# An RNN layer's first eight steps with stationary weights, in a two-layer recurrent kernel

## The chip, the cores and the metric
One core of one Trainium2 chip. The time is that of the device for one execution in microseconds (us); three runs of the kernel before were taken, and one more with a profile.

## What is computed
Batch 8, 256 time steps, width 256, all in float32. Two recurrent layers, each with a residual connection:
```python
def step(prev_h, xw):                      # layer 0, xw = x_t @ Wx + b
    next_h = jnp.tanh(prev_h @ Wh + xw)
# layer 1: z = x1_t @ Wx + b + h @ Wh; i, f, o, g = split(z)
#   c = sigmoid(f) * c + sigmoid(i) * tanh(g);  h = sigmoid(o) * tanh(c)
x = x + layer0(x, cond, ...)
x = x + layer1(x, cond, ...)
```
Both layers start from `cond`. Layer 1's input at step t needs layer 0's output at step t.

## The kernel before
The width of 256 lies on 128 partitions as four tiles of 32 lanes (`TILES`, `LANES`) in two halves (`HALVES`). Four time steps (`PHASES`) of eight batch columns make a group of 32 columns; there are 64 groups. The first layer runs eight steps (`LEAD`) ahead of the second. So the program has a part ahead of the loop, in which the first layer makes steps 0 to 7, and then TensorE's loop (`Fori`, `group`), one iteration a group: four LSTM steps (`lstm_step`, 128 pairs of weight load and matmul each), each followed by one step of the first layer (`rnn_step`) and parts of the LSTM's input product for the next group. The other engines have their instructions written out for all 256 steps. Waits are semaphores set by hand.

A float32 matmul call becomes two pairs of a weight load (LDWEIGHTS) and a MATMUL; a bfloat16 call is one pair. Each call of the helpers `turned` and `lstm_product` covers a column group of 32 of TensorE's columns, and the four column groups take turns.

The first layer's product is "turned": h is stationary (8 to 32 columns), the weights move (64 columns for each tile), and the result in PSUM `rnn_acc` has batch and time on partitions. VectorE transposes it in blocks of 32 by 32 to SBUF (`rnn_turn`, line 289), and ScalarE takes the tanh from there (`rnn_tanh`). Ahead of the loop the bias isn't in the product but comes with the tanh, as a column for each half, hence two tanh instructions a step (line 238). In the loop the bias is a product of `ones` with `b_parts`.

`b_parts` holds both layers' biases as three bfloat16 parts. VectorE scales the biases and splits them (lines 358 to 364), and SyncE's queue then moves each part to `b_parts` (line 159), behind the loads that it issued before: x of the first two groups, rnn_wx, rnn_wh, lstm_wx, x of three more groups, lstm_wh and x_mm. After these comes the rest of x. TensorE needs `b_parts` for `lstm_bias`, ahead of step 5.

VectorE also scales lstm_wx and the g blocks of lstm_wh in place (between its transposes for steps 2, 3 and 4), turns the LSTM's input sums `x_acc` to `x_sums` (line 304) behind the transpose for step 7, and copies them to `gate_acc` (lines 310 and 317). TensorE waits for these (`o_put`) and for lstm_wh_scaled, and enters the loop:
```python
            pe.wait_ge(o_put, 1)
            pe.wait_ge(lstm_wh_scaled, len(G_BLOCKS) * HALVES)
            with nc.Fori(1, T + 1, PHASES, engines=[mybir.EngineType.PE], head_slot={mybir.EngineType.PE: HEAD_SLOT}) as n:
                group(n)
```
Of the kernel before, what the change touches and what calls it, by code (L numbers as in the profile page):

```python
# [4 lines left out]
BATCH, T, D = 8, 256, 256  # L5
GATES = 4
TILES, LANES = 4, 32
HALVES = D // (TILES * LANES)
F = HALVES * LANES
PHASES = LANES // BATCH  # L10
# [8 lines left out]
G_BLOCKS = (2, 5)  # L19
# [4 lines left out]
LEAD = 2 * PHASES  # L24
# [7 lines left out]
def two_layer_program(nc, x, cond, rnn_wx_d, rnn_wh_d, rnn_b_d, lstm_wx_d, lstm_wh_d, biases_d, out):  # L32
# [6 lines left out]
    with ctx:  # L39
        def sbuf(name, shape, dtype=fp32):  # L40
            return ctx.enter_context(nc.sbuf_tensor(name, shape, dtype))
# [4 lines left out]
        def sem(name):  # L46
            return ctx.enter_context(nc.semaphore(name))
# [2 lines left out]
        rnn_wh = sbuf("rnn_wh", [128, HALVES, TILES * F])  # L50
        lstm_wx = sbuf("lstm_wx", [128, HALVES, TILES, GATES * F])
        lstm_wh = sbuf("lstm_wh", [128, HALVES, TILES, GATES * F])
        rnn_b = sbuf("rnn_b", [128, HALVES])

        biases = sbuf("biases", [TILES, BIASES])
        b_split = sbuf("b_split", [TILES, SPLITS, BIASES], bf16)
# [29 lines left out]
        tanh_c = [banks[k][:, 64:64 + BATCH] for k in range(HALVES)]  # L86
        rnn_z = sbuf("rnn_turned", [128, F])[:]

        x_loaded = sem("x_loaded")
        x_next_loaded = sem("x_next_loaded")  # L90
        x_rest_loaded = sem("x_rest_loaded")
# [12 lines left out]
        b_step = sem("b_step")  # L104
        b_parts_ready = sem("b_parts_ready")
        ones_ready = sem("ones_ready")
        bits_set = sem("bits_set")
        idle_zeroed = sem("idle_zeroed")
        c_zeroed = sem("c_zeroed")
# [28 lines left out]
        def cols(p):  # L138
            return slice(BATCH * (p % PHASES), BATCH * (p % PHASES + 1))
# [75 lines left out]

        @block.scalar
        def _(act):
            act.dma_start(cond_down[:], cond).then_inc(cond_loaded, 16)
            act.dma_start(rnn_b[:], rnn_b_d).then_inc(rnn_b_loaded, 16)
            act.dma_start(biases[:], biases_d).then_inc(biases_loaded, 16)  # L220
            act.wait_ge(cond_loaded, 16)

            act.wait_ge(rnn_h_zeroed, 1)
            nc.scalar.activation(rnn_h[:, 0, :, cols(0)], cond_down[:], COPY).then_inc(rnn_h_ready, 1)

            def rnn_tanh(s):
                p = s % PHASES

                act.wait_ge(rnn_z_turned, s + 1)
                if s >= PHASES:  # L230

                    act.wait_ge(x1_ready, min(s - PHASES + 1, T))
                z = rnn_z.rearrange("q (k c) -> q k c", c=LANES)[:, :, cols(p)]
                if s >= LEAD:
                    nc.scalar.activation(rnn_h[:, (s + 1) % PHASES, :, cols(p + 1)], z, TANH).then_inc(rnn_h_ready, 1)  # L235
                else:
                    for k in range(HALVES):
                        last = nc.scalar.activation(rnn_h[:, (s + 1) % PHASES, k, cols(p + 1)], z[:, k], TANH,  # L238
                                                    bias=rnn_b[:, k:k + 1])
                    last.then_inc(rnn_h_ready, 1)  # L240

            def gate_tanh(k, t):
                act.wait_ge(gate_sums_ready[k], t + 1)
                nc.scalar.activation(gates[k][:, 0:IFG], gate_acc[:, IFG0 + k, 0:IFG * BATCH], TANH, scale=SUM_SCALE) \  # L244
                    .then_inc(gates_ready[k], 1)

            def out_tanh(k, t):
                act.wait_ge(o_sums_ready[k], t + 1)
                return nc.scalar.activation(tanh_o[:, k], gate_acc[:, OUT0 + k, 0:BATCH], TANH, scale=SUM_SCALE)  # L249

            def c_tanh(k, t):
                act.wait_ge(c_ready[k], t + 1)
                nc.scalar.activation(tanh_c[k], new_c[k], TANH, scale=0.5).then_inc(tanh_c_ready[k], 1)  # L253

            act.wait_ge(rnn_b_loaded, 16)
            for s in range(LEAD):
                rnn_tanh(s)
            for t in range(T):
                gate_tanh(0, t)
                gate_tanh(1, t)  # L260
                out_tanh(0, t)
                c_tanh(0, t)
                out_tanh(1, t).then_inc(o_ready, 1)
                c_tanh(1, t)
                rnn_tanh(t + LEAD)

        @block.vector
        def _(dve):
# [3 lines left out]
            dve.wait_ge(ones_ready, 1)  # L272
            for n in range(SPLITS):
                nc.vector.memset(ones[LANES * n:LANES * n + 1], 1.0).then_inc(ones_ready, 1)
            for k in range(HALVES):
                nc.vector.memset(gates[k][:, IFG:], 0.0).then_inc(c_zeroed, 1)
            for r in range(RING):
# [7 lines left out]
            def rnn_turn(s):  # L285
                dve.wait_ge(rnn_z_ready, s + 1)
                if s > 0:
                    dve.wait_ge(rnn_h_ready, s + 1)
                nc.vector.transpose(rnn_z, rnn_acc[:, 0:F]).then_inc(rnn_z_turned, 1)  # L289

            def scale(w, first, end, factor, signal):
                run = w[..., LANES * first:LANES * end]
                nc.vector.tensor_scalar(run, run, factor, None, ALU.mult).then_inc(signal, 1)

            def scale_all(w, signal):
                for first, end, factor in GATE_RUNS:
                    scale(w, first, end, factor / SUM_SCALE, signal)

            def turn_x_sums(g):
                dve.wait_ge(x_acc_ready, g + 1)  # L300
                if g > 0:

                    dve.wait_ge(o_put, g * PHASES)
                nc.vector.transpose(x_sums[:], x_acc[:, 0:GATES * F]).then_inc(x_sums_ready, PHASES)  # L304
# [56 lines left out]
            for n in range(SPLITS):  # L361
                link(nc.vector.tensor_copy(b_split[:, n], biases[:]))  # L362
                if n + 1 < SPLITS:
                    link(nc.vector.tensor_tensor(biases[:], biases[:], b_split[:, n], ALU.subtract))  # L364
                if n == 0:
                    rnn_turn(0)

            for s in range(1, LEAD):
                rnn_turn(s)
                if s in (2, 3):  # L370
                    dve.wait_ge(lstm_wx_loaded, 16)
                    scale_all(lstm_wx[:, s - 2], lstm_wx_scaled)
                if s == 4:
                    dve.wait_ge(lstm_wh_loaded, 16)
                    for n in G_BLOCKS:
                        for k in range(HALVES):
                            scale(lstm_wh[:, k], n, n + 1, 2.0, lstm_wh_scaled)
                if s == LEAD - 1:
                    turn_x_sums(0)
                    dve.wait_ge(bits_set, 1)  # L380
                    put_ifg(0)
                    put_o(0)
            for t in range(T):
                if t % PHASES == PHASES - 1 and t + 1 < T:
                    turn_x_sums(t // PHASES + 1)
# [16 lines left out]
        def _(pe):  # L402
# [12 lines left out]
                    nc.tensor.matmul(acc[0:LANES, :], idle[:, 0:LANES], idle[:],  # L415
                                     start=True, stop=True, skip_group_check=True, tile_position=(0, 0))

            def rnn_input(stationary, start=True):
                for k in range(HALVES):
                    turned(rnn_acc, stationary[:, k], lambda j: rnn_wx[:, k, F * j:F * j + F],  # L420
                           start=start and k == 0)

            def rnn_bias():
                turned(rnn_acc, ones[:], lambda j: b_parts[:, j, GATES * F:], start=True)

            def rnn_step(s_reg, s, group_x=None):
                p = s % PHASES
                if group_x is not None:
                    if s > 0:
                        pe.wait_ge(rnn_z_turned, s_reg)  # L430
                    if s >= LEAD:
                        rnn_bias()
                    rnn_input(group_x, start=s < LEAD)
                pe.wait_ge(rnn_h_ready, s_reg + 1)
                for k in range(HALVES):
                    last = turned(rnn_acc, rnn_h[:, p, k, 0:BATCH * (p + 1)],
                                  lambda j: rnn_wh[:, k, F * j:F * j + F])
                last.then_inc(rnn_z_ready, 1)

            def lstm_bias():  # L440
# [65 lines left out]
            spare_bank = x_acc  # L506
            set_bits()
            keep_warm(spare_bank, 8)
            pe.wait_ge(x_loaded, 16)
            pe.wait_ge(rnn_wx_loaded, 16)  # L510
            for s in range(LEAD):
                if s == LEAD - 3:
                    pe.wait_ge(ones_ready, 1 + SPLITS)
                    pe.wait_ge(b_parts_ready, 16 * SPLITS)
                    lstm_bias()
                    pe.wait_ge(lstm_wx_scaled, len(GATE_RUNS) * HALVES)
                    pe.wait_ge(x1_ready, PHASES)
                    lstm_input(x1[:, 0], 0)
                if s == LEAD - 2:
                    lstm_input(x1[:, 0], 1).then_inc(x_acc_ready, 1)  # L520
                if s == 0:
                    rnn_input(x_down[:, 0])
                    pe.wait_ge(rnn_wh_loaded, 16)
                rnn_step(s, s, x_down[:, 1] if s == PHASES else None)
                if s < LEAD - 4:
                    keep_warm(spare_bank, 3)

            pe.wait_ge(o_put, 1)
            pe.wait_ge(lstm_wh_scaled, len(G_BLOCKS) * HALVES)
# [43 lines left out]
```

## Time and profile before
| | |
|---|---|
| runs | 502.67, 502.77, 503.63 us (median 502.77) |
| profiled execution | 503.02 us, span of the core 501.2 us |
| mean granted clock of TensorE | 0.983 |
| PE busy, weight loads busy | 471.4 us (94%), 412.3 us (82%) |
| VectorE, ScalarE busy | 386.9 us (77%), 295.2 us (59%) |
| loop's first matmul | 17.09 us into the span |

The span runs from the first to the last instruction; the execution's own time lies 1.8 us above it. PE is TensorE's matmul, PEld its weight loads, DVE VectorE, ACT ScalarE, POOL GpSimd; SPq and ACTq are the queues that issue transfers. Times within the span are microseconds from its start, and L with a number is the line of the kernel.

### The profile page before, as it was taken

The numbers are of one execution on the slowest core, as the hardware profiler recorded it, in microseconds if no ns is written. First come the engines' busy times: TensorE is split into PE (matmuls) and PEld (weight loads), VectorE is DVE, ScalarE is ACT, GpSimd is POOL, SyncE is SP. The second block draws the span as 40 slices with busy tenths as digits, with TensorE's granted clock in tenths as the row PEclk, the third lists the DMA queues.
The fourth block names the chain that finished last, engine by engine and source line by source line (L and its number), as shares of the span: only waits on it lengthen the run. The fifth ranks groups of instructions, "written<-read, shape, count | busy, mean of one in ns | idle before, by whom it ended". The sixth has DMA issues, their size and how long they took to land.

```text
span 501.2 us, 87021 instructions
## 1 busy us (share of the span) xinstructions
PE 471.4 (94%) x39640; PEld 412.3 (82%) x39640; DVE 386.9 (77%) x3180; ACT 295.2 (59%) x1810; POOL 58.6 (12%) x261
## 2 busy tenths in 40 slices
PE   7489999999999999999999999999999999999997
PEld 3378888888888888888888888888888888888886
DVE  5258888878778888887877878788778788888876
ACT  3236666666566666666666666666655666666665
POOL 2001111111111111111111111111111111111100
PEclk9759999999999999999999999999999999999999
DMA  7300000000000000000000000000000000000000
GB/s 265 125 12 9 16 18 11 14 16 17 9 17 16 9 17 17 13 13 16 16 9 17 16 9 16 16 12 13 17 14 11 17 16 10 16 17 11 13 17 11
DMA packets 29180, 11.62 MB, mean 23 GB/s; under 512 B 28208, under 2 KB 28480, under 8 KB 28736
## 3 DMA queue, kind: packets, MB, share of 16 engines
q1 hardware_dynamic: 28824, 11.06, 8.4%
q14 instruction: 54, 0.44, 0.3%
q8 instruction: 6, 0.10, 0.1%
q10 hardware_dynamic: 296, 0.01, 0.0%
HBM read 6.86 MB, written 2.10 MB: 18 GB/s over the span
## 4 chain that ended last, share of the span: by engine, by line
PE 84%; DVE 8%; issue 3%; ACT 3%; DMA 1%; SPq 0%; ACTq 0%; DVEq 0%
PE gate_acc L450 57%; PE rnn_acc L408 15%; PE x_acc L408 12%; ACT gates L244 3%; DVE terms L324 3%; DVE gate_acc L310 2%; DVE bank L329 1%; DVE lstm_h L338 1%; DMA biases<-biases_dram 1%; DMA b_parts<-b_split 1%; DVE rnn_turned L289 0%; DVE x_sums L304 0%; SPq L159 0%; DVE biases L364 0%; DVE b_split L362 0%
## 5 line engine op out<-in xcount | busy, mean ns | idle before, releaser
L450 PEld LDWEIGHTS gate_acc<-lstm_h,lstm_wh 128*32 128x32 f32 x32768 | 316.3, 111 | 70.4 <-DVE lstm_h L338 63.7
L450 PE MATMUL gate_acc<-lstm_h,lstm_wh 128*32 128x8 f32 x32768 | 337.1, 179 | 22.5 <-DVE lstm_h L338 15.6
L324 DVE SCALAR_TENSOR_TENSOR terms<-gates 128x16 f32<-128x16 f32 x512 | 89.8, 175 | 74.4 <-ACT gates L244 73.2
L244 ACT ACTIVATE gates<-gate_acc 128x24 f32<-128x24 f32 x512 | 97.9, 191 | 65.9 <-PE gate_acc L450 10.4
L235 ACT ACTIVATE rnn_h<-rnn_turned 128x16 f32<-128x16 f32 x256 | 55.4, 216 | 103.2 <-DVE rnn_turned L289 102.8
L408 PE MATMUL rnn_acc<-rnn_wh,rnn_h 128*8 128x64 f32 (+3 forms) x4224 | 112.1, 223 | 3.0 <-ACT rnn_h L238 2.9
L205 POOL TENSOR_TENSOR x<-x_down,rnn_h 128x16 f32<-128x16 f32 x256 | 57.2, 224 | 425.6 <-ACT rnn_h L235 318.7
L329 DVE SCALAR_TENSOR_TENSOR bank<-terms 128x8 f32<-128x8 f32 x512 | 89.5, 175 | 9.0
L253 ACT ACTIVATE bank<-bank 128x8 f32<-128x8 f32 x512 | 83.0, 162 | 22.0 <-DVE bank L329 2.2
L338 DVE SCALAR_TENSOR_TENSOR lstm_h<-tanh_o,bank 128x8 f32<-128x8 f32 x512 | 82.0, 160 | 16.1 <-ACT bank L253 0.2
L249 ACT ACTIVATE tanh_o<-gate_acc 128x8 f32<-128x8 f32 x512 | 89.6, 175 | 2.1 <-PE gate_acc L450 2.0
L408 PE MATMUL x_acc<-lstm_wx,x_mm 128*32 128x256 f32 x1024 | 80.5, 383 | 0.0
L408 PEld LDWEIGHTS rnn_acc<-rnn_wh,rnn_h 128*8 128x8 f32 (+3 forms) x4224 | 71.0, 100 | 5.7 <-ACT rnn_h L238 5.6
L289 DVE STREAM_TRANSPOSE rnn_turned<-rnn_acc 128x64 f32<-128x64 f32 x264 | 66.0, 250 | 5.4 <-PE rnn_acc L408 4.9
L310 DVE COPY gate_acc<-x_sums 128x48 f32<-128x48 f32 x256 | 52.3, 204 | 0.5 <-issue 0.3
L329 DVE SCALAR_TENSOR_TENSOR gates<-terms 128x8 f32<-128x8 f32 x512 | 51.8, 141 | 0.5
L317 DVE COPY gate_acc<-x_sums 128x16 f32<-128x16 f32 x256 | 45.5, 178 | 2.1 <-ACT tanh_o L249 2.0
L346 DVE SCALAR_TENSOR_TENSOR y_down<-lstm_h,x 128x16 f32<-128x16 f32 x256 | 43.4, 170 | 0.3
L304 DVE STREAM_TRANSPOSE x_sums<-x_acc 128x256 f32<-128x256 f32 x64 | 28.4, 444 | 0.5 <-issue 0.4
L408 PE MATMUL rnn_acc<-rnn_wx,x_mm 128*32 128x64 f32 x1024 | 26.8, 223 | 0.0
L408 PEld LDWEIGHTS x_acc<-lstm_wx,x_mm 128*32 128x32 f32 x1024 | 24.7, 111 | 0.3 <-DMA x_mm<-x 0.2
L408 PE MATMUL x_acc<-b_parts,ones 128*32 128x256 bf16 x260 | 19.4, 275 | 0.3 <-DMA b_parts<-b_split 0.3
(32 smaller groups left out, 72.5 us busy)
## 6 DMA issues: line engine op xcount, KB each, us to landing
x_mm<-x_dram SPq DMA_DIRECT2D x65, 32.0 KB, 1.7
x_mm<-x SPq DMA_DIRECT2D x64, 32.0 KB
y_dram<-y_down SPq DMA_DIRECT2D x64, 32.0 KB
x_down<-x_dram SPq DMA_DIRECT2D x1, 1888.0 KB, 7.8
lstm_wx<-lstm_wx_dram SPq DMA_DIRECT2D x1, 1024.0 KB, 5.4
lstm_wh<-lstm_wh_dram SPq DMA_DIRECT2D x1, 1024.0 KB, 7.9
rnn_wx<-rnn_wx_dram SPq DMA_DIRECT2D x1, 256.0 KB, 3.1
rnn_wh<-rnn_wh_dram SPq DMA_DIRECT2D x1, 256.0 KB, 3.4
```

The lines of the kernel that those rows point to most:

```text
L205: nc.gpsimd.tensor_tensor(x1[:, ring(s), :, cols(p)], x_down[:, g, :, cols(p)], rnn_h[:, (s + 1) % PHASES, :, cols(p + 1)], ALU.add).then_ ...
L235: nc.scalar.activation(rnn_h[:, (s + 1) % PHASES, :, cols(p + 1)], z, TANH).then_inc(rnn_h_ready, 1)
L244: nc.scalar.activation(gates[k][:, 0:IFG], gate_acc[:, IFG0 + k, 0:IFG * BATCH], TANH, scale=SUM_SCALE) \
L249: return nc.scalar.activation(tanh_o[:, k], gate_acc[:, OUT0 + k, 0:BATCH], TANH, scale=SUM_SCALE)
L253: nc.scalar.activation(tanh_c[k], new_c[k], TANH, scale=0.5).then_inc(tanh_c_ready[k], 1)
L289: nc.vector.transpose(rnn_z, rnn_acc[:, 0:F]).then_inc(rnn_z_turned, 1)
L310: return nc.vector.tensor_copy(gate_acc[:, IFG0:IFG0 + HALVES, 0:IFG * BATCH] .rearrange("q k (n c) -> q k n c", c=BATCH), part[:, :, :, c ...
L324: nc.vector.scalar_tensor_tensor(out=terms[k][:], in0=gates[k][:, 0:2], scalar=1.0, in1=gates[k][:, 2:4], op0=ALU.add, op1=ALU.mult).then_ ...
L329: return nc.vector.scalar_tensor_tensor(out=out, in0=terms[k][:, 1], scalar=0.5, in1=terms[k][:, 0], op0=ALU.mult, op1=ALU.add)
L338: nc.vector.scalar_tensor_tensor(out=lstm_h[:, (t + 1) % RING, k], in0=tanh_o[:, k], scalar=1.0, in1=tanh_c[k], op0=ALU.add, op1=ALU.mult) ...
L408: last = nc.tensor.matmul(acc[LANES * j:LANES * j + m, 0:moving.shape[-1]], stationary, moving, start=start, stop=True, skip_group_check=True,
L450: last = nc.tensor.matmul(gate_acc[LANES * j:LANES * j + LANES, b, BATCH * i:BATCH * i + BATCH], lstm_wh[:, k, j, LANES * n:LANES * n + LA ...
```

## The change
The first layer's eight steps ahead of the loop no longer turn. `lead_z` is a piece of a PSUM bank (128 partitions, two halves, eight steps, eight columns), laid out as h is. `lead_input` zeroes it, adds the bias of all eight steps as a product of the row `rnn_b` with a row of ones, and adds the x part of all eight steps. `lead_step` adds the product of one step, the weights stationary in blocks of 32 columns and h moving (8 columns). ScalarE takes the tanh from PSUM in one instruction. VectorE makes no transposes for these steps; `rnn_z_turned` is signalled for all eight by a memset of the SBUF tile. The scaling of lstm_wh moves behind `put_o(0)`. `keep_warm` runs once instead of three times after steps 0 to 3, `lstm_bias` and half 0 of the LSTM's input product stand behind step 4 as before (with the second half behind step 5), and rnn_b, now one row of 1 KB, is loaded first on ScalarE's queue. The loop's code is the same.
```diff
-        rnn_b = sbuf("rnn_b", [128, HALVES])
+        rnn_b = sbuf("rnn_b", [1, TILES * F])
+        ones_row = sbuf("ones_row", [1, LEAD * BATCH])
...
+        lead_z = banks[0][:, 128:128 + HALVES * LEAD * BATCH].rearrange("q (k s c) -> q k s c", k=HALVES, c=BATCH)
...
         def _(act):
+            act.dma_start(rnn_b[:], rnn_b_d).then_inc(rnn_b_loaded, 16)
             act.dma_start(cond_down[:], cond).then_inc(cond_loaded, 16)
-            act.dma_start(rnn_b[:], rnn_b_d).then_inc(rnn_b_loaded, 16)
...
-                act.wait_ge(rnn_z_turned, s + 1)
+                if s < LEAD:
+                    act.wait_ge(rnn_z_ready, s + 1)
+                    z = lead_z[:, :, s]
+                else:
+                    act.wait_ge(rnn_z_turned, s + 1)
+                    z = rnn_z.rearrange("q (k c) -> q k c", c=LANES)[:, :, cols(p)]
...
+                nc.scalar.activation(rnn_h[:, (s + 1) % PHASES, :, cols(p + 1)], z, TANH).then_inc(rnn_h_ready, 1)
...
+            nc.vector.memset(ones_row[:], 1.0).then_inc(ones_row_ready, 1)
+
+            nc.vector.memset(rnn_z, 0.0).then_inc(rnn_z_turned, LEAD)
...
-                if n == 0:
-                    rnn_turn(0)
-
-            for s in range(1, LEAD):
-                rnn_turn(s)
-                if s in (2, 3):
-                    dve.wait_ge(lstm_wx_loaded, 16)
-                    scale_all(lstm_wx[:, s - 2], lstm_wx_scaled)
-                if s == 4:
-                    dve.wait_ge(lstm_wh_loaded, 16)
-                    for n in G_BLOCKS:
-                        for k in range(HALVES):
-                            scale(lstm_wh[:, k], n, n + 1, 2.0, lstm_wh_scaled)
-                if s == LEAD - 1:
-                    turn_x_sums(0)
-                    dve.wait_ge(bits_set, 1)
-                    put_ifg(0)
-                    put_o(0)
+
+            dve.wait_ge(lstm_wx_loaded, 16)
+            for k in range(HALVES):
+                scale_all(lstm_wx[:, k], lstm_wx_scaled)
+            turn_x_sums(0)
+            dve.wait_ge(bits_set, 1)
+            put_ifg(0)
+            put_o(0)
+            dve.wait_ge(lstm_wh_loaded, 16)
+            for n in G_BLOCKS:
+                for k in range(HALVES):
+                    scale(lstm_wh[:, k], n, n + 1, 2.0, lstm_wh_scaled)
...
+            def lead_product(out, weights, moving):
+
+                for half in range(HALVES):
+                    for j in range(TILES):
+                        first = F * j + LANES * half
+                        last = nc.tensor.matmul(out[LANES * j:LANES * j + LANES, half], weights[:, first:first + LANES],
+                                                moving, start=False, stop=True, skip_group_check=True,
+                                                tile_position=(0, LANES * j))
+                return last
+
+            def lead_input():
+                for j in range(TILES):
+                    nc.tensor.matmul(lead_z[LANES * j:LANES * j + LANES].rearrange("q k s c -> q k (s c)"),
+                                     idle[:, 0:LANES],
+                                     idle[:, 0:HALVES * LEAD * BATCH].rearrange("q (k c) -> q k c", k=HALVES),
+                                     start=True, stop=True, skip_group_check=True, tile_position=(0, LANES * j))
+                lead_product(lead_z, rnn_b, ones_row[:].rearrange("q (s c) -> q s c", c=BATCH))
+                for k in range(HALVES):
+                    lead_product(lead_z.rearrange("q k (g p) c -> q k g (p c)", p=PHASES), rnn_wx[:, k],
+                                 x_down[:, 0:LEAD // PHASES, k])
+
+            def lead_step(s):
+                pe.wait_ge(rnn_h_ready, s + 1)
+                for k in range(HALVES):
+                    last = lead_product(lead_z[:, :, s], rnn_wh[:, k], rnn_h[:, s % PHASES, k, cols(s)])
+                last.then_inc(rnn_z_ready, 1)
...
+            pe.wait_ge(ones_row_ready, 1)
+            pe.wait_ge(rnn_b_loaded, 16)
             pe.wait_ge(x_loaded, 16)
             pe.wait_ge(rnn_wx_loaded, 16)
+            lead_input()
+            pe.wait_ge(rnn_wh_loaded, 16)
             for s in range(LEAD):
-                if s == LEAD - 3:
+                lead_step(s)
+                if s < PHASES:
+                    keep_warm(spare_bank, 1)
+                if s == PHASES:
                     pe.wait_ge(ones_ready, 1 + SPLITS)
                     pe.wait_ge(b_parts_ready, 16 * SPLITS)
                     lstm_bias()
                     pe.wait_ge(lstm_wx_scaled, len(GATE_RUNS) * HALVES)
                     pe.wait_ge(x1_ready, PHASES)
                     lstm_input(x1[:, 0], 0)
-                if s == LEAD - 2:
+                if s == PHASES + 1:
                     lstm_input(x1[:, 0], 1).then_inc(x_acc_ready, 1)
-                if s == 0:
-                    rnn_input(x_down[:, 0])
-                    pe.wait_ge(rnn_wh_loaded, 16)
-                rnn_step(s, s, x_down[:, 1] if s == PHASES else None)
-                if s < LEAD - 4:
-                    keep_warm(spare_bank, 3)
```

## Rows read from the trace of the kernel before
**Rows 1.** The page: span; busy us, mean ns of one, idle before.
```profile
span 501.2 us, 87021 instructions
...
L249 ACT ACTIVATE tanh_o<-gate_acc 128x8 f32<-128x8 f32 x512 | 89.6, 175 | 2.1 <-PE gate_acc L450 2.0
```
**Rows 2.** The chain of waits from 0 to 40: start, us, what.
```profile
9.02 2.60 DMA b_parts<-b_split
...
16.50 0.58 issue
17.09 1.27 PE gate_acc L450 x101
18.36 2.05 issue
...
23.07 1.36 issue
...
25.69 0.77 PE x_acc L408 x7
...
27.27 0.60 issue
...
30.70 1.03 issue
...
33.68 1.79 PE gate_acc L450 x128
...
37.51 0.43 PE x_acc L408 x8
```
**Rows 3.** Windows between the holes: us, busy and count of each engine, clock.
```profile
0.00:16.90 16.90, 11.05 (x216) 5.14 (x216) 8.47 (x47) 5.44 (x18) 3.53 (x13) 1.00 0.79 283
16.90:20.40 3.50, 1.27 (x127) 1.21 (x128) 0.74 (x6) 0.67 (x4) 0.00 (x0) 0.72 0.08 16
20.40:24.40 4.00, 2.61 (x126) 2.34 (x125) 1.05 (x8) 0.65 (x4) 0.22 (x1) 0.50 0.06 12
```
**Rows 4.** DMA queues in 0.1 us from 9.9, 17.7 and 22.0: packets, MB, share.
```profile
q8 instruction: 1, 0.02, 54.9%
...
q8 instruction: 1, 0.02, 65.9%
...
q8 instruction: 1, 0.02, 62.6%
```
**Rows 5.** Timeline from 0 to 13: start, us, engine, line, what, idle before.
```profile
4.41 0.55 PEld L408 LDWEIGHTS rnn_acc<-rnn_wx,x_down 128*32 128x32 f32 x16 [0.44 <-issue]
...
8.43 0.42 PE L408 MATMUL rnn_acc<-rnn_wh,rnn_h 128*24 128x64 f32 x16 [0.33 <-ACT rnn_h L238]
...
8.92 0.25 DVE L289 STREAM_TRANSPOSE rnn_turned<-rnn_acc 128x64 f32<-128x64 f32 x1 [1.07 <-PE rnn_acc L408]
...
9.20 0.49 ACT L238 ACTIVATE rnn_h<-rnn_turned,rnn_b 128x8 f32<-128x8 f32 x2 [0.83 <-DVE rnn_turned L289]
...
9.74 0.27 PEld L408 LDWEIGHTS rnn_acc<-rnn_wh,rnn_h 128*32 128x32 f32 x16 [0.76 <-ACT rnn_h L238]
```
**Rows 6.** Timeline of a step of the loop at full clock.
```profile
103.69 1.22 PEld L450 LDWEIGHTS gate_acc<-lstm_h,lstm_wh 128*32 128x32 f32 x128 [0.30 <-DVE lstm_h L338]
```
**Rows 7.** Windows around the clock's fall and after its return, columns as in rows 3.
```profile
18.40:18.60 0.20, 0.00 (x0) 0.00 (x0) 0.20 (x3) 0.20 (x2) 0.00 (x0) 0.64 0.00 0
...
35.60:500.00 464.40, 446.93 (x38676) 394.95 (x38664) 371.44 (x3081) 284.45 (x1760) 54.20 (x244) 1.00 0.06 14
```
**Rows 8.** Transfers issued from 0 to 20: KB, us from issue to landing.
```profile
x_mm<-x_dram SPq DMA_DIRECT2D x1, 32.0 KB, 7.6
...
rnn_b<-rnn_b_dram ACTq DMA_DIRECT2D x1, 1.0 KB, 3.3
```
**Rows 9.** Timeline of VectorE from 11 to 17, columns as in rows 5.
```profile
11.73 0.59 DVE L293 TENSOR_SCALAR lstm_wh<-lstm_wh 128x128 f32<-128x128 f32 x4
...
15.69 0.41 DVE L304 STREAM_TRANSPOSE x_sums<-x_acc 128x256 f32<-128x256 f32 x1
...
16.32 0.17 DVE L317 COPY gate_acc<-x_sums 128x16 f32<-128x16 f32 x1
```

More of the change, by code:

```diff
@@ L106, in two_layer_program @@
         ones_ready = sem("ones_ready")
+        ones_row_ready = sem("ones_row_ready")
         bits_set = sem("bits_set")
@@ L227, in rnn_tanh @@
                 p = s % PHASES
-                act.wait_ge(rnn_z_turned, s + 1)
+                if s < LEAD:
[4 more added lines that the diff above has]
+                    z = rnn_z.rearrange("q (k c) -> q k c", c=LANES)[:, :, cols(p)]
                 if s >= PHASES:
                     act.wait_ge(x1_ready, min(s - PHASES + 1, T))
[L233 to L236, printed above, removed]
-                    for k in range(HALVES):
-                        last = nc.scalar.activation(rnn_h[:, (s + 1) % PHASES, k, cols(p + 1)], z[:, k], TANH,
-                                                    bias=rnn_b[:, k:k + 1])
-                    last.then_inc(rnn_h_ready, 1)
+                nc.scalar.activation(rnn_h[:, (s + 1) % PHASES, :, cols(p + 1)], z, TANH).then_inc(rnn_h_ready, 1)
             def gate_tanh(k, t):
@@ L253, in c_tanh @@
                 nc.scalar.activation(tanh_c[k], new_c[k], TANH, scale=0.5).then_inc(tanh_c_ready[k], 1)
-            act.wait_ge(rnn_b_loaded, 16)
             for s in range(LEAD):
@@ L364, in _ @@
                     link(nc.vector.tensor_tensor(biases[:], biases[:], b_split[:, n], ALU.subtract))
-                if n == 0:
-                    rnn_turn(0)
-            for s in range(1, LEAD):
-                rnn_turn(s)
-                if s in (2, 3):
-                    dve.wait_ge(lstm_wx_loaded, 16)
-                    scale_all(lstm_wx[:, s - 2], lstm_wx_scaled)
-                if s == 4:
-                    dve.wait_ge(lstm_wh_loaded, 16)
-                    for n in G_BLOCKS:
-                        for k in range(HALVES):
-                            scale(lstm_wh[:, k], n, n + 1, 2.0, lstm_wh_scaled)
-                if s == LEAD - 1:
-                    turn_x_sums(0)
-                    dve.wait_ge(bits_set, 1)
-                    put_ifg(0)
-                    put_o(0)
+            dve.wait_ge(lstm_wx_loaded, 16)
[9 more added lines that the diff above has]
+                    scale(lstm_wh[:, k], n, n + 1, 2.0, lstm_wh_scaled)
             for t in range(T):
@@ L416, in keep_warm, with rnn_input @@
                                      start=True, stop=True, skip_group_check=True, tile_position=(0, 0))
-            def rnn_input(stationary, start=True):
+            def rnn_input(stationary):
                 for k in range(HALVES):
-                    turned(rnn_acc, stationary[:, k], lambda j: rnn_wx[:, k, F * j:F * j + F],
-                           start=start and k == 0)
+                    turned(rnn_acc, stationary[:, k], lambda j: rnn_wx[:, k, F * j:F * j + F])
             def rnn_bias():
@@ L428, in rnn_step @@
                 if group_x is not None:
[L429 to L433, printed above, removed]
+                    pe.wait_ge(rnn_z_turned, s_reg)
+                    rnn_bias()
+                    rnn_input(group_x)
                 pe.wait_ge(rnn_h_ready, s_reg + 1)
@@ L558 @@
         "rnn_wx": down(np.asarray(L0_cond_Wx)), "rnn_wh": down(np.asarray(L0_cond_Wh)),
-        "rnn_b": down(np.asarray(L0_cond_b)),
+        "rnn_b": np.asarray(L0_cond_b).reshape(1, TILES * F),
         "lstm_wx": weights(L1_cond_Wx), "lstm_wh": weights(L1_cond_Wh),
```

## The prediction
> **What bounds the kernel now.** I read the page first, for the span [rows 1]. The profiled execution took 503.02 us, 1.8 us more than its span of 501.2; the median of the runs is 502.77. The loop's code isn't touched, and from 35.6 us on it runs at full clock [rows 7], TensorE's 128 pairs of weight load and matmul per LSTM step one after another. So the change can only move the time at which the loop starts, and what its first iteration meets. Everything else here is read from the first 36 us.
>
> The chain of waits [rows 2] says what holds each part of that stretch. The first layer's eight steps do not: at 9.02 the chain lies on the transfer of b_parts, which lands at 11.61 and is what `lstm_bias` waits for. Steps 5 to 7, the transpose of x_acc and the filling of gate_acc follow, and the loop's first matmul is at 17.09. Then come four holes of the kind "issue", in which PE waits for nothing that the profile shows: 2.05, 1.36, 0.60 and 1.03 us.
>
> These holes carry my forecast. Between two of them PE runs 125 to 128 pairs [rows 3], and one packet of 0.02 MB of the queue of kind "instruction" starts a while ahead of each resumption [rows 4]. I read a hole as TensorE reaching the end of a block of code (some 128 pairs, with the few instructions of its sequencer counted in) while the next is on its way. Starts of the blocks after the loop's head: 17.09, 20.41, 24.43, 27.87, 31.74. So a block is usable 3.3 to 4.0 us after the one ahead of it was entered (3.32, 4.02, 3.44, 3.87; mean 3.7), however fast PE works, and its packet starts 0.65 us after that entry (17.7) at the least and 1.65 (22.0, and 29.5 likewise; 25.5 lies between) at the most.
>
> **The same ahead of the loop.** Only one packet of that queue moves before the loop, at 9.9 [rows 4]. By 0.65 to 1.65 us, a block was entered between 8.3 and 9.25, which is when PE issued step 2 and its three keep_warm matmuls (8.43 on, [rows 5]). By the code these are pairs 79 to 97. The loop's head, at a block's start by `head_slot`, must be in the block that this packet brought, as no later packet comes before 17.7. The code ahead of the loop is 216 pairs [rows 3] and about nine sequencer instructions, some 220 pairs' worth, so that block starts no earlier than 220: the entered boundary lies at 92 to 98, the next at 220 to 226, a third, not reached before, at 348 to 354.
>
> **The change, part by part.** Code ahead of the loop: set_bits 16 pairs, keep_warm 8, lead_input 4 + 16 + 32, eight steps of 32, four keep_warm, lstm_bias 4, lstm_input 16: 356, with ten or so sequencer instructions about 361. It passes the third boundary by 7 to 13 pairs, inside step 7 (329 to 360). So the loop's head lands in a block further on, and that block is asked for only when step 7 is issued.
>
> A lead step. Before, 1.31 us from step to step (8.43 to 9.74): product, transpose 0.25, two tanh 0.49, waits [rows 5]. After, 32 pairs instead of 16. In the loop 128 loads take 1.22 us [rows 6], 9.5 ns each, so 32 take 0.31 to 0.34, and the last result comes some 0.17 later; one tanh from PSUM is 0.175 at 8 columns [rows 1] and I take 0.2 for 16; two semaphore waits of 0.05. Sum 0.80 to 0.85, a saving of 0.5 a step. The Trainium skill (TensorE: Matmul & The Clock Gate, section LDWEIGHTS) gives a weight load its columns divided by 1.2 in ns. By that 32 columns are 27 ns, 32 loads 0.85 us, and a step 1.35, no gain. The 9.5 ns a load of rows 6 contradicts it for loads that go to four column groups, as here too.
>
> Its start. x and rnn_wx let PE go at 4.4 as before. lead_input is 52 pairs, 0.5 us at 9.5 ns a pair [rows 6] and 1.8 at the 34 ns of the 16 pairs from 4.41 [rows 5]; I take 1.0, between these ends, and both lie inside the wait for b_parts below. So step 0 at 5.4, steps 0 to 4 over at about 9.5. rnn_b is now one row, issued first; even with its former 3.3 us [rows 8] it lands at 4.1. cond goes out 0.44 later, hidden by the table load until 3.60. The two memsets fit the idle time of VectorE before the biases land at 4.7; if not they would cost 0.1 to 0.3 of the b_parts chain. A late second block (asked for at 5.3, usable at 8.6 to 9.3, needed in step 4) costs at most 0.6, inside the wait that follows.
>
> b_parts stays. The saving of the steps ends here: PE stands from 9.5 until b_parts lands. Its issue comes 0.2 us earlier (no transpose in the split chain), up to 1.2 if biases land sooner without the 128 small packets of rnn_b ahead. But b_parts queues behind x_mm, issued at 3.53, which took 7.6 us and landed at 11.1 [rows 8]. So between 11.1 and 11.6; I take 11.3. The gain so far is 0.3.
>
> Behind it (T = 11.3). Bias and input half 0 take until T + 0.75 (0.3, then 0.43 for 8 pairs [rows 2]); step 5 issues until T + 1.1; input half 1 until T + 1.5, its result at T + 1.7; step 6 meanwhile has its h, and issues at T + 1.55; step 7 at T + 2.35, that is 13.65. It was 15.02. At half clock 128 pairs are 1.79 us against 1.22 and the x_acc work of 8 pairs 0.77 against 0.43 [rows 2, 6]: some 0.8 more in all, step 7 at 14.45. I think half clock likelier, since PE now stands 2 us with less keep_warm work ahead of it, where before it dropped only at 18.46 [rows 7].
>
> VectorE after x_acc: the transpose and the two copies went from 15.69 to 16.49, 0.80, to which the four scalings of lstm_wh, 0.59, are now added behind them [rows 9], where before step 4's slack hid them. That is done at T + 3.1 (14.4), or 15.2 at half clock. The seven transposes that stood ahead of it on VectorE are gone, and rnn_tanh no longer waits for them.
>
> The head of the loop. Asked for 0.1 after step 7 begins, it is usable 3.3 to 4.0 later: 17.05 to 17.75 at full clock, 17.85 to 18.55 at half. If the jump to the head asks anew, the time counts from 14.5 or 15.3: up to 19.2. Against 17.09 before, the loop starts 0 to 2.1 us later; I take 1.1, by half clock and a little for the jump. Its first iteration then goes block by block as before, at the same 3.3 to 4.0 us each, so the shift reaches the end whole: 503.02 + 1.1 = 504.1 for that execution, 503.9 for the median.
>
> The Trainium skill (Runtime: NRT & Kernel Launch, section Instruction fetch mechanics) says that code is streamed in 16 KiB blocks of 256 instructions and that a crossing is mostly hidden. The block size agrees with rows 3 and 4; the hiding does not, four crossings cost 5.0 us [rows 2]. Were it hidden here, the second case below would hold.
>
> **The rivals.** 0.2% is 1.0 us, about what a measurement of this kernel can tell from no change.
>
> First, the forecast (0.62): the head's block is late. 502.8 to 504.9. Slower 0.38, same 0.21, and 0.03 that the block comes so quickly after all that it is faster.
>
> Second, the other side (0.23): the block is there in time, because the boundaries lie over 13 pairs later than I read them or more than one block is kept ahead. Then VectorE decides: 14.4 or 15.2, and 0.6 for the entry as at 16.50 [rows 2], so the loop starts at 15.0 or 15.8 instead of 17.09. 1.3 to 2.1 us faster, less 0.3 for a longer stretch at half clock: 500.9 to 501.8, near 501.4. For it: no hole is seen ahead of the loop before. Against it: the one packet at 9.9 and the holes behind every block. It decides once the code ahead is shorter than the third boundary.
>
> Third (0.03): loads of 32 columns bind, as slow as the 16 at 4.41, 34 ns each [rows 5]. Then 32 take 1.1 us and a step 1.6; step 4 ends at 13.4 and all behind it moves by 2.1 less the 0.3 already counted. With the block in time the loop starts at 16.8 to 17.6: 503.0, the same. Against it rows 6.
>
> Fourth (0.05): the clock comes back late. It returned at 35.5, 3.8 us after the last hole's end at 31.74 [rows 2, 7]. PE's work takes some 1.4 times as long at half clock (1.79 against 1.22, less what waits take either way), so a us at half clock loses 0.3. If it takes twice the 3.8, that is 1.1 more on top of the first case: 505.0. Slower.
>
> Fifth (0.07): block wait and earlier steps cancel, 502.8. Same.
>
> **The numbers.** Slower 0.38 + 0.05 = 0.43; same 0.21 + 0.02 (of the second) + 0.03 + 0.07 = 0.33; faster 0.03 + 0.21 = 0.24. The range reaches from the second case's end to the first with a late clock: 501.0 to 505.3. The forecast's own is 502.8 to 504.9.
>
> **What would show it.** Lead steps of about 0.8 us; PE idle from 9.5 to b_parts at 11.1 to 11.6; step 7 near 14; and then an "issue" hole of 2 to 3 us ahead of the loop's first L450, with a 16 KB packet near 15 to 16, and packets near 6 to 7 and 10 to 11 for the blocks before. If the first matmul of the loop is at 15 to 16 without a hole, the step on the boundaries is wrong. If b_parts lands before 10.8, the queue behind x_mm was misread.

## The result, and the profile after

| | before | after |
|---|---|---|
| median of six runs each | 503.2 us | 508.18 us (507.0 to 509.92) |
| ratio of after to before | | 1.0101, 95% interval 1.0083 to 1.012 |
| profiled execution, span | 503.02, 501.2 us | 509.56, 507.8 us |
| loop's first matmul | 17.09 us | 22.68 us |
| from there to the end of the execution | 485.9 us | 486.9 us |

Slower by 1.0%, 5 us. The direction is the one forecast, the size is four to five times the forecast 1.1 us. As forecast, the loss lies ahead of the loop and in its first iteration: in the profiled executions the loop starts 5.6 us later and the rest takes 1.0 us more. The profiled execution of the changed kernel is itself 1.4 us above its median, so these 6.6 us are more than the 5.0 between the medians, and the 1.0 is no more than executions of one kernel differ by.

The page of the changed kernel: the span, the clock in 40 slices, and the queue that brings code to TensorE. Before, this last row said 6 packets and 0.10 MB:
```profile
span 507.8 us, 87280 instructions
...
PEclk9658999999999999999999999999999999999999
...
q8 instruction: 8, 0.13, 0.1%
```
Two packets more are two more blocks of code, all ahead of the loop. The chain of waits from 0 to 36 us shows what they cost:
```profile
8.76 0.30 PE bank L441 x14
9.06 2.85 issue
11.91 0.49 PE bank L441 x18
...
15.49 0.39 PE bank L441 x25
15.88 2.60 issue
18.48 0.27 PE bank L441 x7
18.75 3.93 issue
22.68 1.91 PE gate_acc L473 x127
24.60 1.37 issue
```
Read the counts. A step has 32 pairs, and the holes fall in the middle of step 4 (14 and 18) and of step 7 (25 and 7). Nothing in the program waits there: PE stops because its code stops. A third hole lies between step 7 and the loop. In the chain before, only 0.58 stood there [rows 2]. The queues in 0.1 us from 9.5, from 16.0 and from 20.2 show the packets that end these holes:
```profile
q8 instruction: 1, 0.02, 59.2%
...
q8 instruction: 1, 0.02, 61.3%
...
q8 instruction: 1, 0.02, 59.9%
```
The windows on either side of the second packet (length, busy and count of PE, PEld, DVE, ACT and POOL, clock, DMA share, and last the GB/s that all transfers move) show that it starts when the loads end:
```profile
11.90:16.00 4.10, 3.66 (x127) 2.55 (x127) 0.96 (x6) 0.55 (x3) 0.66 (x3) 0.60 0.90 387
16.00:18.40 2.40, 0.00 (x0) 0.00 (x0) 0.31 (x3) 0.00 (x0) 0.00 (x0) 1.00 0.04 13
```
The lead steps did get shorter. The timeline of a step (start, us, engine, line), which answers to [rows 5]:
```profile
7.25 0.44 PE L441 MATMUL bank<-rnn_h,rnn_wh 128*32 128x8 f32 x32
...
7.77 0.18 ACT L243 ACTIVATE rnn_h<-bank 128x16 f32<-128x16 f32 x1 [0.57 <-PE bank L441]
...
8.00 0.35 PEld L441 LDWEIGHTS bank<-rnn_h,rnn_wh 128*32 128x32 f32 x32 [0.41 <-ACT rnn_h L243]
```
From 7.25 to 8.00 is 0.75 us a step; it was 1.31. Last, windows with the clock as their third number from the end, which answer to [rows 7]:
```profile
11.60:15.00 3.40, 3.09 (x102) 2.16 (x102) 0.06 (x1) 0.37 (x2) 0.44 (x2) 0.52 0.97 395
...
18.50:35.00 16.50, 8.98 (x475) 8.13 (x479) 3.73 (x30) 3.20 (x20) 0.66 (x3) 0.50 0.04 8
...
42.40:500.00 457.60, 442.02 (x38226) 390.61 (x38222) 365.98 (x3039) 280.23 (x1736) 54.00 (x244) 1.00 0.06 14
```
The clock fell in the hole of step 4, at 11.7. It was up again from 15.1 to 18.5, in step 7 and its hole, and back for good at 42.4 against 35.5 before.

### The profile page after: what moved, and what is told of

Read it like the earlier page. It is cut to its first block, busy times and chain, and to the rows that moved or that the text cites. A ratio compares the mean times of both kernels' runs of the same rounds, so it can differ in the third digit from the quotient of the medians.

```text
span 507.8 us, 87280 instructions
## 1 busy us (share of the span) xinstructions
PE 473.4 (93%) x39780; PEld 415.0 (82%) x39780; DVE 384.9 (76%) x3174; ACT 292.3 (58%) x1802; POOL 58.1 (11%) x261
## 4 chain that ended last, share of the span: by engine, by line
PE 84%; DVE 7%; issue 5%; ACT 3%; DMA 1%; POOL 0%; SPq 0%; POOLq 0%
PE gate_acc L473 56%; PE rnn_acc L407 15%; PE x_acc L407 12%; ACT gates L247 3%; DVE terms L329 2%; DVE gate_acc L315 2%; DVE bank L334 1%; DVE lstm_h L343 1%; PE bank L441 1%; PE x_acc L414 1%; DMA x_mm<-x 1%; ACT rnn_h L243 0%; DVE rnn_turned L294 0%; ACT bank L256 0%; DVE x_sums L309 0%
## 5 line engine op out<-in xcount | busy, mean ns | idle before, releaser
L407 PE MATMUL rnn_acc<-rnn_wh,rnn_h 128*8 128x64 f32 (+3 forms) x4096 | 109.0, 224 | 0.0
L407 PEld LDWEIGHTS rnn_acc<-rnn_wh,rnn_h 128*8 128x8 f32 (+3 forms) x4096 | 69.2, 100 | 0.0
L294 DVE STREAM_TRANSPOSE rnn_turned<-rnn_acc 128x64 f32<-128x64 f32 x256 | 63.9, 250 | 1.6 <-PE rnn_acc L407 1.1
L407 PE MATMUL x_acc<-b_parts,ones 128*32 128x256 bf16 x260 | 19.7, 279 | 0.0
```

Source lines behind the costliest of these rows:

```text
L407: last = nc.tensor.matmul(acc[LANES * j:LANES * j + m, 0:moving.shape[-1]], stationary, moving, start=start, stop=True, skip_group_check=True,
```

## The experiments

Theory A is that of the prediction: TensorE's code comes in blocks, and the length of the code ahead of the loop decides. The trace after adds a second half to it: a block comes later while other loads are in flight. Theory B: the half clock and the new order of the lead work cost the time. Theory C came up on the way and is told where it did. The experiments ran on three chips, and each ratio is to runs of the kernel before on the same chip; the rows rest on 4 to 12 executions, those with 140 pairs, with three keep_warm and with x after a step on four. "Instructions" are TensorE's ahead of the loop, counted from the code: two a pair and those of its sequencer. The two times within the span are each from one profiled execution.

| kernel | instructions | loop starts | clock back | profiled | ratio, 95% interval |
|---|---|---|---|---|---|
| before | 441 | 17.09 | 35.5 | 503.02 | |
| before, 3 pairs more | 447 | 17.31 | 36.5 | 503.96 | 1.0005 (0.9994 to 1.0015) |
| before, 8 pairs more | 457 | 20.97 | 39.5 | 507.14 | 1.0055 (1.0037 to 1.0073) |
| before, 140 pairs more | 721 | 23.35 | 41.6 | 508.92 | 1.0111 (1.0095 to 1.0127) |
| after | 722 | 22.68 | 42.4 | 509.56 | 1.0101 (1.0083 to 1.012) |
| after, three keep_warm | 738 | 22.63 | 42.9 | 510.15 | 1.0102 (1.0086 to 1.0118) |
| after, short code | 689 | 18.84 | 38.7 | 506.09 | 1.0034 (1.0023 to 1.0045) |
| after, x after a step | 722 | 19.31 | 40.5 | 508.08 | 1.013 (1.0113 to 1.0147) |
| after, x in iteration 2 | 722 | 20.78 | 42.1 | 508.11 | 1.007 (1.0056 to 1.0085) |
| short code, x in iteration 2 | 689 | 15.65 | 36.7 | 502.74 | 0.9986 (0.9976 to 0.9996) |
| the same, lstm_wh late | 689 | 16.58 | 36.7 | 503.62 | 0.9991 (0.9976 to 1.0007) |
| before, x in iteration 2 | 441 | 16.83 | 35.5 | 502.69 | 0.9998 (0.9985 to 1.0011) |

**Length of the code alone, in the kernel before.** Behind step 7 and ahead of the waits for the loop:
```diff
+            for _ in range(3):   # 8 and 140 in the other two
+                nc.tensor.matmul(banks[1][0:LANES, 256:264], idle[:, 0:LANES], idle[:, 0:BATCH],
+                                 start=True, stop=True, skip_group_check=True, tile_position=(0, 0))
             pe.wait_ge(o_put, 1)
```

> The kernel before with 3 extra pairs (6 instructions, tiny matmuls of zeros into an unused corner of PSUM) between step 7 and the loop. Theory A (blocks of code: the code ahead of the loop may not pass the boundary behind instruction 449; before has 441): 447, still under it, so the loop starts at 17.1 to 17.3 and the time is that of before within 0.2%. Theory B (what costs the time in the changed kernel is the half clock and the new order of the lead work, not the length of the code): the same as before too.

> The kernel before with 8 extra pairs (16 instructions) in the same place. Theory A: 457 instructions pass the boundary, the head of the loop is in a block that is asked for at 15.2 to 16.6 only, while the rest of x still moves until 17.2; usable 3.3 to 4 us later, so the loop starts at 19 to 20.5 and the time is 2 to 3.5 us above before (0.4 to 0.7%), with a second hole of kind issue ahead of the first L450 matmul. Theory B: eight tiny matmuls in a stretch in which PE is idle cost nothing, within 0.2% of before.

> The kernel before with 140 extra pairs (280 instructions, tiny matmuls of zeros) behind step 7: 721 instructions ahead of the loop, as many as in the changed kernel, with nothing else of it. Theory A: the block behind 449 is there, the one behind 705 is asked for at 15.6 and comes at 20.9 as the loop's did with 8 pairs; the loop's own block is asked for then and comes at 24.3 to 24.9; the time is 7 to 7.8 us above before, near 511. If it were the pairs themselves: 140 at 20 ns are 2.8 us at most, half of it hidden, and the time is at most 506.5.

Three pairs cost nothing that is measured. Eight pairs, of zeros, in a stretch in which PE is idle, cost 0.55%. The chain of waits of the kernel with 8 pairs:
```profile
17.03 3.94 issue
20.97 1.91 PE gate_acc L455 x127
```
The 0.58 ahead of the loop [rows 2] became 3.94, which is 3.4 of the 3.9 us that the loop starts later; the other 0.5 is b_parts, which landed at 12.22 in this execution. With 140 pairs, the same view:
```profile
16.03 3.40 PE bank L420 x132
...
19.79 3.56 issue
23.35 1.91 PE gate_acc L455 x104
```
Again one full wait ahead of the head, of 3.56. The boundary behind 705 itself shows no hole, as the pads took until 19.8 and its block had come by then; my expectation of 7 to 7.8 us counted one there and gave too much, measured are 5.5 (509.46 against 503.99). The pads are not free here: the 140 ran from 15.86 to 19.79, 3.9 us or 28 ns each, where I had put 20, and by themselves they move the loop's start from 17.09 to about 19.8. So its time is that of the changed kernel partly by chance. What it shows is the 3.56 behind the pads: a last block that is asked for only near the end of the code costs a full wait in this kernel too, without any edit of the lead steps. Theory A holds for the step from 447 to 457 instructions, and Theory B doesn't explain it.

**The changed kernel made shorter.** The bias goes to PSUM by VectorE, after the zeroing matmuls, instead of by 16 pairs:
```diff
-                lead_product(lead_z, rnn_b, ones_row[:].rearrange("q (s c) -> q s c", c=BATCH))
+            nc.vector.tensor_copy(lead_z.rearrange("q k s c -> q k (s c)"),
+                                  rnn_b[:].unsqueeze(2).broadcast_to([128, HALVES, LEAD * BATCH]))
```

> The changed kernel with the bias of the lead steps written to PSUM by VectorE instead of by 16 pairs of matmuls: about 690 instructions ahead of the loop instead of 723, under the boundary behind instruction 705. Same arithmetic otherwise. Theory A: the hole in step 4 stays (until about 11.9), the hole in step 7 goes; the loop's block is asked for at 11.9, its packet waits until about 16 as in the changed kernel, usable near 18.5; the loop starts at 18.3 to 18.8 instead of 22.7 and the time is near 504.6 (changed kernel 508.2). Theory B: nothing of it touches clock or order, 508 within 1.

```profile
8.83 3.64 issue
...
16.80 2.04 issue
18.84 1.91 PE gate_acc L479 x127
```
The hole in step 7 is gone, the loop starts at 18.84 (18.3 to 18.8 were expected), and two thirds of the loss go with 33 instructions (505.68 against 503.77, 1.9 us, where I had expected about 1.4). The remaining 2.04 ahead of the loop and the long first hole led to the question of why a block takes so long here.

**The loads out of the way.** The 1888 KB of x issued later, in the changed kernel:
```diff
-            sp.dma_start(x_down[:, NEXT_X:GROUPS], x[:, NEXT_X:GROUPS]).then_inc(x_rest_loaded, 16)
...
                 load_x_mm(g + RING + 1)
+                if g == 0:   # g == 1 in the second kernel
+                    sp.dma_start(x_down[:, NEXT_X:GROUPS], x[:, NEXT_X:GROUPS]).then_inc(x_rest_loaded, 16)
```

> The changed kernel with one change: the 1888 KB load of the rest of x is issued after the first loop step instead of at 9.4 us. Theory A with a block's packet held back by the loads in flight: the block asked for at 11.9 comes in 3.7 us instead of 6.6, so the hole in step 7 goes (or is under 0.5 us), the head's block is asked for at 15.5 and usable at 19.2; the loop starts near 19.3 and the time is near 504.9. Theory A with a wait that does not depend on the loads: the holes stay, 508.2. Theory B: 508.2 as well.

> The changed kernel with the rest of x issued in the second iteration of the loop, some 35 us in, when all of the loop's code has been loaded. Theory A (a block's packet waits for the loads in flight): the loop starts at 19.2 to 19.4, as with the load after the first loop step, but the hole of 3.1 us that came there in the first iteration is again 0.6 to 1; the time is 2.2 us above before, near 505.9, 0.4 to 0.5% above it. Theory C (moving the load of x costs by itself, since transfers of the loop queue behind it): near 508 to 510 as in the run before.

The chain with x after the first loop step:
```profile
9.79 2.20 issue
...
15.94 3.37 issue
19.31 1.91 PE gate_acc L474 x127
...
25.00 1.26 issue
...
29.08 3.08 issue
```
Ahead of the loop it is as expected: 0.46 us is left of the hole in step 7, and the loop starts at 19.31 (19.3 expected). The packet asked for at the end of step 4's hole started at 13.3, some 1.3 us behind the entry, instead of 16.0, 4.1 behind it. But where x now moves, in the first iteration, the hole that was 0.6 (27.27 in [rows 2]) is 3.08, and its packet started at 29.8, 3.5 us after the block before was entered (26.26). The queues in 0.1 us from 13.3 and from 29.8:
```profile
q8 instruction: 1, 0.02, 70.5%
...
q1 hardware_dynamic: 5, 0.08, 176.2%
q8 instruction: 1, 0.02, 56.2%
```
That is both halves of the effect in one run: take the load away and the block is quick, put it elsewhere and a block there is slow. As a time this kernel was no gain (510.0 median, above the changed kernel; its profiled execution, 508.08, is the lowest of its four). I had forecast 504.9 and had not thought of the blocks of the first iteration. The profiled execution is explained by them; that the other three took 509.6 to 510.9 stays open.

With x in iteration 2 that hole isn't there and the loss shrinks from 1.0 to 0.7%, not to the 0.4 to 0.5% expected. The loop started at 20.78, not at 19.3. Two things differ from the run before. b_parts landed at 12.48 and was waited for (0.40 ahead of its first matmul), and the clock fell at 11.4 and not at 13.2, so that step 7 began at 15.84 and not at 14.65; the packet of the head's block started at 17.8 and not at 16.8. That packet also took longer until its code ran, 3.0 us for 2.5. Theory C, that moving x costs by itself, is refuted for a move to iteration 2 by the last row of the table; a move into iteration 1 was not tried in the kernel before:

> The kernel before, with the rest of x issued in the second iteration of the loop and nothing else. Theory A: its loop's block is asked for at 8.6 and comes at about 11 in any case, so the loop starts at 17.1 to 17.3 and the time is that of before within 0.1%; then the gain of the kernel with all three causes removed is that of the lead steps. If the gain was that of the load alone, this one is 0.1 to 0.2% faster too.

**The weights out of the way.** lstm_wh, 1024 KB, is issued behind b_parts, about 9.4 instead of 3.1, in the kernel with short code, x in iteration 2 and the scaling of lstm_wh ahead of the transpose of x_acc:

> The kernel with all three causes removed, and lstm_wh (1024 KB) issued behind b_parts, at about 9.4 instead of 3.1. Theory A: the packet of the block asked for at 5.7 starts by 8 instead of 9.4, as the loads in flight then end at about 7.5, so the hole in step 4 ends by 10 instead of 11.7; lstm_wh lands near 13.5, and the loop starts at 14.3 to 15.5. If the hole is not due to the loads in flight, it ends at 11.7 as before and the late load can only cost.

The queues in 0.1 us from 7.6, and the chain:
```profile
q8 instruction: 1, 0.02, 58.2%
```
```profile
9.59 4.89 DMA lstm_wh<-lstm_wh_dram
...
16.58 1.91 PE gate_acc L480 x127
```
The packet came at 7.6 instead of 9.3 in the kernel without this edit, and the hole ended at 10.1 instead of 11.7, as expected of loads in flight. The late lstm_wh, landing at 14.48, then set the end itself (VectorE's scaling and transpose behind it), so it was no better than the kernel without this edit. 14.3 to 15.5 was forecast for the loop, 16.58 measured, as the load took 4.9 us and not four.

**Theory B by itself.** `keep_warm(spare_bank, 3)` in place of 1 after steps 0 to 3:

> The changed kernel with three keep_warm matmuls after each of steps 0 to 3 instead of one (16 more instructions, 739 ahead of the loop). Theory B (TensorE's half clock from 11.6 us on is the cause): the clock holds until the loop, steps 5 to 7 are shorter, and the time falls by 1 us or more. Theory A: the steps wait for blocks of code in any case, the same time as the changed kernel within 0.7 us, 1.0% above before; the boundary behind 449 is met a little earlier in step 4.

1.0102 against 1.0101. The clock fell at 12.2 all the same, since the hole of step 4 (9.7 to 12.4) stayed: matmuls that keep TensorE busy don't help where it has no code to run. As the clock fell here too, this run doesn't show what the half clock alone costs.

**All three causes removed.** The version with the fewest waits, short code, x in iteration 2 and the scaling of lstm_wh earlier:

> All three causes removed: the bias by VectorE (about 690 instructions ahead of the loop), the rest of x in the second iteration, and the scaling of lstm_wh ahead of the transpose of x_acc. Theory A: one hole ahead of the loop, in step 4 until 12.0; the loop's block, asked for there, is usable at 15.7 to 16, steps 5 to 7 end at about the same time, so the loop starts at 15.8 to 16.3 against 17.1 before; the time is 0.8 to 1.3 us below before, near 502.7. If the stationary steps themselves cost (Theory B): no better than the changed kernel, 508, or at best equal to before.

```profile
9.37 2.37 issue
...
15.00 0.65 issue
15.65 1.91 PE gate_acc L480 x127
```
503.3 us against 503.99, 0.9986 with an interval that ends at 0.9996: barely faster than before (0.7 us; 0.8 to 1.3 were expected), and 1% faster than the change as it was made. The loop starts at 15.65, slightly ahead of the forecast 15.8. So with its code short and x out of the way the kernel with the new lead steps starts its loop 1.2 to 1.4 us earlier (against 16.83 and 17.09, one profiled execution each), of which 0.7 us arrives in the median. The kernel with late lstm_wh, 0.9991, has an interval that reaches 1.0007, so this gain is at the edge of what these runs can tell.

## Why the prediction was wrong

Its mechanism, that blocks of code come late and that the head's is asked for only in step 7, held. One term was too small: the time that a block takes while loads move, and with it two holes that the sum had at 0.6 and at nothing.

- **The lead steps**: 0.75 us each, forecast 0.80 to 0.85; step 0 at 5.7, forecast 5.4. The size of a step was right to 0.1, its start 0.3 late.
- **cond** landed at 4.39, not hidden by the table load as I said, but behind it lay lead_input, until 5.7; it cost nothing. The biases were usable 0.13 earlier (4.58 for 4.71), so b_parts was issued 0.26 earlier, at the lower end of my bounds.
- **The boundaries**: forecast at 220 to 226 and 348 to 354 pairs; the holes come after 222 pairs and 127 pairs later. Right, as was that the head's block is asked for in step 7.
- **The step that failed**: "a block is usable 3.3 to 4.0 us after the one ahead of it was entered, however fast PE works". I took it from the loop, where no load is in flight ([rows 3]: 16 and 12 GB/s), and used it where loads move 300 GB/s. The second block was entered in step 0, at 5.7 (the boundary lies 256 instructions ahead of the first hole), and was usable at 11.91: 6.2 us. The third took from 11.91 to 18.48, 6.6 us. The head's block, with the loads over, took 4.2 (18.48 to 22.68).
- **What hung on it**: "a late second block costs at most 0.6, inside the wait that follows" (the step ended at about 12.4 instead, with 2.85 us of hole where I had the wait for b_parts until 11.3), and the third block in time for step 7, which was a hole of 2.60. With step 7 beginning at 15.49 against the forecast 14.45 (1.0), the hole in it (2.6, and 0.3 from the step's beginning to the boundary) and the head's block at 4.2 for 3.7 (0.5), the 18.2 or so that I took for the loop's start becomes 22.6; measured 22.68. How much of the first 1.0 is the hole's stays open: nothing in this kernel waited for b_parts, which was there by 12.26 at the latest, and in the kernels with 3, 8 and 140 pairs more and in the one with x in iteration 2 it landed at 11.91 to 12.48, later than the 11.1 to 11.6 that I allowed.
- **The clock**: it fell at 11.7, the half clock that I took as the likelier. It came back 19.7 us after the loop's start, against 18.4 before. The remaining 1.0 us of the profiled executions goes with that: from the loop's start to the end took 485.6 to 486.2 us where the clock was back within 18.7 us of it (before, before with x in iteration 2, 8 and 140 pairs more), 486.7 where it took 19.2 (3 pairs), and 486.9 to 487.5 where it took 19.7 to 21.3 (the others without the one that moved x into the first iteration). That is a correlation over profiles; no run changed the clock alone. My fourth rival had this at 1.1 us and a chance of 0.05.
- **The loop's body** did not change: from the clock's return to the end took 467.5 us before and 467.2 after.
- **The second rival**, a block in time and a gain, came near when the code was short and x out of the way: the loop started at 15.65, within its 15.0 to 15.8, though still behind a hole of 2.37 in step 4 and one of 0.65 ahead of the head. Its condition (code shorter than the third boundary) was met at 689 instructions. Its 501.4 was too hopeful: 503.3 was the median. The start was as it had it; what it lost lies behind, where the clock came back 21.0 us after the loop's start and the rest took 487.1 us against 485.9.
- **The rule of the Trainium skill** (Runtime: NRT & Kernel Launch, section Instruction fetch mechanics) that a crossing is mostly hidden is contradicted by the 8 pairs that cost 0.55%. In these traces a crossing was hidden only where TensorE took longer over a block than the next needed to come, as over the block that the kernel before entered at about 8.6 and left at 17.09.

The one idea that was missing: a forecast that rests on a fetch must read that fetch's delay from a stretch with the same traffic. The packet at 9.9 before was no such reading, as it came when the load of lstm_wh was near its end (issued at 3.05, it took 7.9 us), and so looked quick.
